# Rounding the attention's weights by head group, with the first values behind the first transposes

### What is the reference?

```python
def _weight_quant(w):
    s = 1.0 / jnp.clip(jnp.mean(jnp.abs(w)), 1e-05)
    return jnp.clip(jnp.round(w * s), -1.0, 1.0) / s
def _L0_attn_ref(x, w_qkv, w_proj):
    qkv = _bitlinear(x, w_qkv).reshape(B, N, 3, H, D)       # 16 heads of 32
    q, k, v = (qkv[:, :, 0], qkv[:, :, 1], qkv[:, :, 2])
    attn = jnp.einsum('bnhd,bmhd->bhnm', q, k) * SCALE
    attn = jax.nn.softmax(jnp.where(causal, attn, NEG), axis=-1)
    out = jnp.einsum('bhnm,bmhd->bnhd', attn, v).reshape(B, N, C)
    return _bitlinear(out, w_proj)
x = _layernorm(x + attention(x))
x = _layernorm(x + long_convolution(x, gated by ctx, filter k))
x = _layernorm(x + mixture_of_experts(x))
```

### What does the change do?

The weights of queries, keys and values are rounded in five parts, not three: the columns of queries and keys of head groups 0, 1, 2 (each 128 x 4 x 2 x 128), then all values, then head group 3. The projection's weights become part 5. Products of a head group follow as soon as its part is there. The values of batch 0 move from the prologue behind the first four transposes of probabilities, with two uses of the banks of their own. VectorE waits for both before it reuses `xinv`. `kfh` and `kfl` are made in the first step and behind the third maxima of batch 0.

```diff
-PROLOGUE = [("xqT", 0), ("rs", 0), ("qk", 0), ("qk", 1), ("qk", 2), ("v", 0), ("v", 1)]
+PROLOGUE = [("xqT", 0), ("rs", 0), ("qk", 0), ("qk", 1), ("qk", 2)]
+FIRST_V = [("first_v", 0), ("first_v", 1)]
+        first_order = first_order[:G] + FIRST_V + first_order[G:]
+        def rounded_part(n, w):
+            parts = w.rearrange("p c (s o) -> p c s o", s=3)
+            return parts[:, :, 2, :] if n == 3 else parts[:, :, 0:2, (n - n // 4) * P:(n - n // 4 + 1) * P]
 # ScalarE
             def round_weights(n):
                 act.wait_ge(wrounded, n + 1)
-                if n < 3:
-                    cols = slice(n * D, (n + 1) * D)
-                    nc.scalar.activation(wqkv[:, :, cols], wstage[:, :, cols], ACT.Copy,
+                if n < HG + 1:
+                    nc.scalar.activation(rounded_part(n, wqkv[:, :, :]), rounded_part(n, wstage[:, :, :]), ACT.Copy,
                                          bias=-MAGIC).then_inc(wq_ready, 1)
...
                         pT_copy(b, w, G * q + k)
+                    if q == 0 and first:
+                        round_weights(3)
+                        values(0, w, "first_v")
+                        round_weights(4)
                     if q + 1 < STEPS or not final:
                         exps(b, q + 1)
+                    if q == 0 and first:
+                        act.wait_ge(k_in, 16)
+                        nc.scalar.activation(kfh[:, :], kf[:, :], ACT.Copy).then_inc(kh_ready, 1)
...
             round_weights(1)
             round_weights(2)
-            act.wait_ge(k_in, 16)
-            nc.scalar.activation(kfh[:, :], kf[:, :], ACT.Copy).then_inc(kh_ready, 1)
             exps(0, 0)
-            values(0, prologue)
             batch(0, True, False)
 # VectorE
             front_diag(0)
             round_weights(1)
-            round_weights(2)
...
                 maxima(b, 1)
                 if first:
                     dve.wait_ge(x_rest, 16)
+                    for t in range(TB):
+                        dve.wait_ge(w_free[w.side("first_v", t)], w.after("first_v", t))
                     front_maxima(1)
...
                 maxima(b, 2)
+                if first:
+                    dve.wait_ge(kh_ready, 1)
+                    nc.vector.tensor_tensor(kfl[:, :], kf[:, :], kfh[:, :].bitcast(F32),
+                                            ALU.subtract).then_inc(kl_ready, 1)
...
             front_qk(0, 0, prologue)
+            round_weights(2)
             maxima(0, 0)
             front_qk(0, 1, prologue)
+            round_weights(3)
             front_qk(0, 2, prologue)
-            dve.wait_ge(kh_ready, 1)
-            nc.vector.tensor_tensor(kfl[:, :], kf[:, :], kfh[:, :].bitcast(F32), ALU.subtract).then_inc(kl_ready, 1)
+            round_weights(4)
             batch(0, True, False, ahead=2, skips=False)
 # TensorE
                     if q == 0:
+                        if first:
+                            pe.wait_ge(wq_ready, 4)
+                            for t in range(TB):
+                                front_v(t, w, "first_v")
+                            pe.wait_ge(wq_ready, 5)
                         front_qk(3, w)
...
+                        else:
+                            for t in range(TB):
+                                pe.wait_ge(w_free[w.side("first_v", t)], w.after("first_v", t))
                         weigh(0, w)
...
             pe.wait_ge(wq_ready, 1)
-            for j in range(HG - 1):
-                front_qk(j, prologue, (0,))
+            front_qk(0, prologue)
             pe.wait_ge(wq_ready, 2)
-            for j in range(HG - 1):
-                front_qk(j, prologue, (1,))
+            front_qk(1, prologue)
             pe.wait_ge(w_free[prologue.side("qk", 0)], prologue.after("qk", 0))
             score(0, 0, prologue)
             pe.wait_ge(wq_ready, 3)
-            for t in range(TB):
-                front_v(t, prologue)
-            for side in range(WorkBanks.SIDES):
-                pe.wait_ge(w_free[side], work_banks(0, True, False).earlier(side))
+            front_qk(2, prologue)
             batch(0, True, False, prologue)
```

More of the change, by code:

```diff
@@ L814, in projection_sum, with values @@
                                      accum_out=wsum[:, C + c:C + c + 1]).then_inc(wabs_done, 1)
-            def values(i, w):
+            def values(i, w, kind="v"):
                 inv = vinv if not isinstance(i, int) or i > 0 else xinv
                 for t in range(TB):
-                    side = w.side("v", t)
+                    side = w.side(kind, t)
                     act.wait_ge(v_ready, i * TB + t + 1)
@@ L868, in batch @@
                     if q == 3 and first:
-                        round_weights(3)
+                        round_weights(5)
                     if q == 3 and not first and not final:
@@ L1114, in _ @@
             quantise_rows(x1[:, 0:TB, :], xs, xqf, xq, x0, xq_ready)
-            ws = Steps(dve, wstep, 10)
+            ws = Steps(dve, wstep, 12)
             ws.begin(0)
@@ L1136, in round_weights @@
             def round_weights(n):
-                w, k = (wstage[:, :, n * D:(n + 1) * D], 0) if n < 3 else (pstage[:, :, :], 1)
+                w, k = (rounded_part(n, wstage[:, :, :]), 0) if n < HG + 1 else (pstage[:, :, :], 1)
                 ws.done(nc.vector.tensor_scalar(w, w, wrecip[:, k:k + 1], MAGIC, ALU.mult, ALU.add))
@@ L1727, in front_qk, with front_v @@
                     last.then_inc(qk_ready, 1)
-            def front_v(t, w):
-                side = w.side("v", t)
-                pe.wait_ge(w_free[side], w.before("v", t))
+            def front_v(t, w, kind="v"):
+                side = w.side(kind, t)
+                pe.wait_ge(w_free[side], w.before(kind, t))
                 for c in range(C):
@@ L1794, in transpose_oq @@
             def transpose_oq(j, t, w):
-                pe.wait_ge(wq_ready, 4)
+                pe.wait_ge(wq_ready, 6)
                 side = w.side("oqT", t)
```

### What did one profiled run look like?

The page is one execution under the profiler, slowest core; times in us unless marked ns, Lnnn a source line. Parts: engine busy times, 40 slices in busy tenths (PEclk is TensorE's granted clock), DMA queues, the critical chain, the costliest instruction groups (busy, mean ns, idle before and its releaser), DMA issues.

```text
span 712.8 us, 13693 instructions
## 1 busy us (share of the span) xinstructions
PE 610.6 (86%) x4226; PEld 431.2 (60%) x4226; DVE 558.6 (78%) x1341; ACT 398.4 (56%) x1068; POOL 373.8 (52%) x300
## 2 busy tenths in 40 slices
PE   0766989889889759889799999999688999999990
PEld 0445666666666537667577777777566764555430
DVE  3667898999997878999988787878877755666385
ACT  4798898999999922122112121222246872677443
POOL 1000032233232349889889999999514663455443
PEclk9898999999999969999899999999899999999996
DMA  8989989999997040184211232121209513454383
GB/s 341 387 272 300 291 225 161 171 177 153 181 178 135 7 163 13 61 169 141 66 66 66 68 131 66 66 83 60 83 6 200 149 69 116 146 163 141 128 290 122
DMA packets 68892, 103.60 MB, mean 145 GB/s; under 512 B 3888, under 2 KB 40752, under 8 KB 68336
## 3 DMA queue, kind: packets, MB, share of 16 engines
q1 hardware_dynamic: 58240, 83.77, 45.1%
q0 software_dynamic: 10608, 19.29, 11.3%
HBM read 91.99 MB, written 50.45 MB: 200 GB/s over the span
## 4 chain that ended last, share of the span: by engine, by line
PE 55%; DVE 23%; ACT 12%; issue 5%; DMA 2%; POOL 1%; SPq 0%; DVEq 0%; POOLq 0%; ACTq 0%
PE ps L1927 23%; PE ps L2151 5%; DVE probs L1174 4%; ACT probs L785 4%; PE ps L1929 3%; PE ps L1757 3%; PE ps L1766 3%; PE ps L2021 2%; PE ps L1723 2%; PE ps L2172 2%; DVE kvl L1379 2%; PE ps L1808 2%; PE ps L2195 1%; DVE prod L1387 1%; PE ps L2125 1%
## 5 line engine op out<-in xcount | busy, mean ns | idle before, releaser
L1927 PE MATMUL ps<-kvh,toep 128*128 128x512 f32 x576 | 154.9, 424 | 7.7 <-DVE prod L1387 6.2
L901 ACT ACTIVATE kvh<-kv 128x1024 fp32r<-128x1024 f32 x64 | 54.2, 847 | 173.6 <-POOL kv L606 172.3
L1927 PEld LDWEIGHTS ps<-kvh,toep 128*128 128x128 f32 x576 | 112.1, 195 | 47.1 <-issue 21.0
L606 POOL TENSOR_TENSOR kv<-x1T,ctxT 128x1024 f32 (+1 forms) x63 | 129.6, 2079 | 16.6 <-PE ps L1929 10.1
L785 ACT ACTIVATE probs<-probs,small 128x128 f32<-128x128 f32 (+1 forms) x256 | 112.4, 446 | 1.7 <-DVE small L1174 1.7
L1387 DVE TENSOR_TENSOR prod<-ps,ctxT 128x2048 f32<-128x2048 f32 x32 | 73.2, 2288 | 26.1 <-PE ps L1929 25.5
L1174 DVE CUSTOM_DVE_ANT_0 probs<-ps,maskb 128x128 f32<-128x128 f32 (+1 forms) x256 | 73.3, 352 | 13.3 <-PE ps L1757 12.7
L548 POOL TENSOR_TENSOR small<-small 128x2 f32<-128x2 f32 x7 | 5.0, 712 | 134.7 <-DVE small L1226 134.7
L1397 DVE TENSOR_REDUCE red<-prod 128x256 f32<-128x2048 f32 x32 | 73.2, 2286 | 2.3
L1927 PE MATMUL ps<-kvl,toep 128*128 128x512 f32 x288 | 71.0, 390 | 2.6 <-DVE kvl L1379 2.6
L1766 PE MATMUL ps<-ident,probs 128*128 128x128 f32 x384 | 56.3, 286 | 10.7 <-ACT probsT L794 7.8
(11 more groups left out here) (215 smaller groups left out, 1200.1 us busy)
## 6 DMA issues: line engine op xcount, KB each, us to landing
slot_dram<-kpad SPq DMA_DIRECT2D x1, 17476.0 KB, 143.8
toep_dram<-k_dram SPq DMA_DIRECT2D x1, 16384.0 KB, 67.8
toep<-toep_dram SPq DMA_DIRECT2D x16, 1024.0 KB, 5.3
w<-w_t POOLq DMA_DIRECT2D x3, 2048.0 KB, 16.1
slot_x<-slot_dram SPq DMA_DIRECT2D x39, 128.5 KB, 2.1
ctxT<-ctx_t SPq DMA_DIRECT2D x1, 4096.0 KB, 29.8
yg<-y_dram SPq DMA_DIRECT2D x16, 256.0 KB, 3.5
out<-orow SPq DMA_DIRECT2D x16, 256.0 KB, 2.1
```

The lines of the kernel that those rows point to most:

```text
L606: nc.gpsimd.tensor_tensor(kv[:, s, mc:mc + 2, :].rearrange("p c (b j i) -> p (c b) j i", b=B, i=FI), over_i(filter_cols(x1T, h)[:, rows, : ...
L901: nc.scalar.activation(kvh[:, s, mc, :], kv[:, s, mc, :], ACT.Copy).then_inc(kvh_ready, 1)
L1927: nc.tensor.matmul(bank(s * C + lc), toep[:, q, k, part, block_], moving[:, s, mc, :], start=mc == 0 and part == 0 and not low, stop=low a ...
```

### What were the times without the change?

| what | value |
| --- | --- |
| profiled execution, its own time | 714.58 us |
| its span in the profile | 712.8 us |
| busy PE, DVE, ACT, POOL | 610.6, 558.6, 398.4, 373.8 us |
| first 26.75 us: PE, DVE, ACT busy | 9.29, 13.64, 15.12 us |
| 26.75 to 36.39 us: PE, DVE, ACT busy; granted clock of PE | 5.87, 5.94, 6.61 us; 0.68 |
| 36 to 93 us: PE, DVE, ACT busy | 43.66, 42.96, 51.20 us |
| zeroing of `slot_dram`: issued, then landed after | 93.57 us, 143.8 us |
| first load of filters issued | 250.16 us |

### What was predicted before the run?

It took a start chain through VectorE, ScalarE and TensorE, then ScalarE, to set the pace. Of 1.5 us gained, less part of 0.72 us for later filter splitting, 1.1 us would reach the end: 714.9 us, range 712.6 to 717.4.

### Did it help?

Run time stayed within half a per cent, up by 0.44%.

The changed kernel takes 717.85 us (median of 20 runs, 714.13 to 721.25) against 714.72 us of the kernel before (median of 20 beside it), a ratio of 1.0044 with a 95% interval of 1.0026 to 1.0062: some 3.1 us slower. Timed once more beside another set of runs it gave 1.0028 (0.9999 to 1.0058). Runs that the chip disturbed are left out of all ratios and means. The granted clock, PEclk in the profile, is TensorE's, as a share of 2.4 GHz.

A forecast was written before the change was run, and what follows sets the result against it.

The forecast's parts named there:

- a gain of 1.5 us at the second exponentials of batch 0: Start of batch 0: second exponentials were to begin at 34.9 us, against 36.39 us before.
- The first step: Start of batch 0: with two groups ahead of the first scores, first exponentials were to begin about 3.4 us earlier.
- half of a whole: Weight rounding: a head group has half the columns, so 0.64 us a VectorE pass and 0.96 us a ScalarE copy.
- mostly given back: Batch 0, first probabilities to second exponentials: added ScalarE work and waiting were to return most of the 3.4 us.
- the sum from the first to the second exponentials: Batch 0, from near 26.9 us: 2.4, 1.9, 1.1, 1.6 and 1.0 us were to give 34.9 us.
- VectorE's part: Batch 0: VectorE's wait for the first values was to leave it about the same gain, 1.5 us.
- The way to slower that the prediction named: Transfer queue: zeroing near 250 us, a load 11 us late against 5.8 us slack, end near 720.5 us; slower 0.06.

### Why was the prediction wrong?

It forecast 714.9 us, 1.1 us faster than the 716.03 us of the kernel before, with 712.6 to 717.4 us as its range, from a gain of 1.5 us at the second exponentials of batch 0. Measured were 717.85 us against 714.72 us, a ratio of 1.0044 (1.0026 to 1.0062).

**The main cause is the place of the first values.** Their rounding copy, their products and the copies of the products now lie in a row between the first and the second exponentials, and ScalarE, VectorE and TensorE all wait on that row. With the values put back ahead of the transposes, and the rounding by head group and the late filters kept, the kernel took 714.71 us, a ratio of 0.9992 (0.9964 to 1.0020): its interval lies below that of the changed kernel, though it overlaps that of the second timing, 1.0028 (0.9999 to 1.0058). It began the first exponentials of batch 1 at 54.82 us and not at 57.62 us. With ScalarE's copy of the values' weights made twice, 1.9 us more of the same wait, the changed kernel took 720.85 us, 1.0073 (1.0037 to 1.0109), which points the same way.

**The first step held.** The first exponentials were to begin 3.4 us earlier; they began at 23.38 us and not at 26.75 us, 3.4 us earlier. Two more traces of the changed kernel, as it is and with the filters later, have 23.53 and 23.40 us; in others of its variants they began as late as 24.82 us. The parts were a little dearer than half of a whole: 0.75 us for a pass of VectorE of 1,024 columns against 1.28 us for 2,048, and 1.05 us for a copy of ScalarE against 1.91 us. And this gain was to be mostly given back; it was.

**The step that failed is the sum from the first to the second exponentials.** It went, from 26.9 us, by 2.4 us for four copies of transposes, 1.9 for the rounding copy, 1.1 of waiting for the first product, 1.6 for the rest of the values and 1.0 for the last group: 34.9 us. Measured, in the same order, were 3.04, 1.92, 1.98, 2.29 and 0.95 us from 26.91 us: 37.09 us, 0.70 us later than the 36.39 us of the kernel before, not 1.5 us earlier.

- 1.57 us of the 2.2 us are the values' products. They were priced at the full clock, as four had run before (1.04 us at 28.48 us). But the granted clock had fallen by 30.4 us, in the 2.49 us for which TensorE stood idle ahead of them, and it ran them at half the clock (1.2 GHz), eight in 3.59 us. The table of the kernel before, with 0.68 as the granted clock from 26.75 to 36.39 us, had warned of it: the fall was there already, at 30.1 us, only other work ran in it. With TensorE kept at work through that wait by products without use, the same eight took 1.90 us, the wait for the first was 1.13 us and the rest 1.45 us, near the 1.1 and 1.6 us of the forecast, and the second exponentials began at 35.69 us. The Trainium skill, "TensorE: Matmul & The Clock Gate", section "Wait — 56ns, not 53.3ns?", gives 426.7 ns and 215.7 ns from start to start for 512 columns at the two clocks. The traces agree nearly: eight would be 3.41 us and 1.73 us by these figures, an estimate, and took 3.59 us and 1.90 us with the end of the last.
- 0.64 us are the copies of transposes. ScalarE stood idle 1.44 us among them: the transposes of three heads waited for VectorE's copy out of a bank of PSUM (27.43 us, 0.68 us long), which VectorE came to only after it had rounded the values' weights (1.28 and 1.23 us).

**VectorE's part was wrong in sign too.** The forecast gave it, which has to wait for the first values, about the same gain of 1.5 us. It waited 4.66 us for the copies of the values and went on at 36.39 us, against 35.67 us before.

**The forecast had no term for the clock of the rest of the run.** The 0.70 us is still there at the first exponentials of batch 1 (57.62 against 56.92 us), but it is less than the 3.1 us measured. The mean granted clock of a run fell from 0.9583 (71 runs) to 0.9535 (32 runs): half the clock over 66.6 us of a run and not 59.5 us. Of the 7.1 us the traces place 3.4 us in the front, where the half clock lasted 10.2 us in place of 6.8 us; what they cost is within the 0.70 us. The other 3.7 us fall in different batches in different executions and weren't traced to their waits. Within the runs of one kernel, over the 178 runs of all kernels timed, 1 us more of half clock goes with 0.26 us more time. So 3.7 us more would go with some 1.0 us, an estimate, and 0.7 + 1.0 = 1.7 us is less than the 2.0 us (1.0028) and the 3.1 us of the two timings: 0.3 to 1.4 us stay without an account.

That the clock's part is time, not only a companion of it, isn't settled. With three waits of TensorE filled, the mean clock went back to 0.9589 and the ratio to 1.0000 (0.9973 to 1.0027); with the same and the filters made early, to 0.9577 and 1.0025 (0.9993 to 1.0058); with only the waits for the values filled, to 0.9556 and 1.0020 (0.9985 to 1.0054). In the first two the clock is higher by 0.0054 and 0.0042 than the changed kernel's, with standard errors of 0.0020 and 0.0017; the intervals of the times overlap the changed kernel's, the first by 0.0001 only. The traces show how such a gain is lost: in all three the clock fell once more between 51 and 58 us, and the first exponentials of batch 1 began at 59.77, 58.17 and 57.80 us, not before the changed kernel's 57.62 us. With only the waits for the values filled, 1.4 us won at the second exponentials went that way. The fall doesn't come from the filling alone: it is there too in the traces of the changed kernel with the filters split early and with them split later, and not in two traces of the changed kernel as it is.

**The way to slower that the prediction named was not the one that came.** It was the queue of transfers: the zeroing landing late and holding up the filters. (A load 11 us late against a slack of 5.8 us, on top of 714.9 us, makes 720.1 us; 720.5 us was forecast.) It did land late, at 256.4 us, after the first load was issued, and cost nothing that shows: with the filters split 6 us later still it landed at 263.8 us, the first filter product began 15.3 us after the load was issued, as before (15.1 us), and the ratio was 1.0020 (0.9988 to 1.0053), no higher than the changed kernel's. With the values put back it landed at 260.7 us, 11.4 us after the load was issued, and the ratio was 0.9992. With the filters split early it landed at 241.7 us, and the ratio was 1.0024 (0.9987 to 1.0061).

### What carries over to other kernels?

An earlier start counts only to the next point where the engines meet: here 3.4 us won at the first exponentials were 0.7 us lost at the second, because work that had run beside other work was put between two steps that wait for each other. When a product is moved behind a wait, price it at the clock that the trace of before shows for the stretch it moves into (here half, 3.59 us in place of 1.90 us), and count the waits of every engine that needs its result. Where single executions scatter by some us, as here with the granted clock, one profile's end can hide the difference: compare marks of the stretch that was changed, and the clock over many runs.

### What was not expected of the hardware?

- Executions of one kernel differ in where TensorE's clock falls: two traces of the changed kernel had half the clock near 239 to 245 us, that of the kernel before had it at 105.2 to 108.6 us and not there. Such a fall of 3.4 us cost ScalarE's chain some 1.6 us: from the fourth exponentials of batch 0 to the first of batch 1 the changed kernel took 5.16 us, and the kernel with only the waits for the values filled 6.74 us in its trace, with a fall in between; with all three waits filled, alone and with early filters, it was 6.72 us with a fall as well.
- Transfers between places in DRAM that are queued ahead of a load, and land after it is issued (256.4, 260.7 and 263.8 us against 251.2, 249.3 and 256.1 us), delayed the first product that needs it by no more than 0.4 us in the traces.
